# The rows of two attentions' bfloat16 parts laid under each other by DMA inside SBUF in place of copies on ScalarE and VectorE

## The chip, the cores and the metric

The kernel runs on one core of one Trainium2 chip. The metric is the device time of one execution in microseconds; three executions of the kernel before were timed, and a further one was profiled.

## The reference

Eight batch elements of 512 tokens with 128 channels pass four layers, each an attention and a feed-forward part, each behind a layer norm that is scaled and shifted per element (adaLN), each added to the stream with a gate. Weights and input are float32. The change touches the two softmax attentions alone.

```python
for l, (attn, ffn) in enumerate(layers):              # l = 0..3; x is [8, 512, 128]
    sa, ca, ga, sb, cb, gb = modulation(l)
    x = x + ga * attn(layernorm(x) * (1 + ca) + sa)
    x = x + gb * ffn(layernorm(x) * (1 + cb) + sb)

def L2_attn(x):                                       # 16 heads of 8 channels, causal
    q, k, v = split(x @ w_qkv + b_qkv)
    p = softmax(where(causal, q @ k.T / sqrt(8), -inf))
    return concat_heads(p @ v) @ w_out + b_out

def L3_attn(x):                                       # 8 heads of 16 channels
    xn = (x - mean) * rsqrt(var + 1e-5) * gamma + beta
    p = softmax((xn @ Wq + bq) @ (xn @ Wk + bk).T / 4)
    return sum_over_the_8_heads(p @ v_wide)           # after a reshape that mixes the axes
```

## The kernel before, in words

A batch element is held with its 128 channels on the partitions and its 512 tokens in the free dimension. Its way is cut in two halves. The first half is the load of x, ln1, a0 (L0's attention), ln2, f0, ln3, a1 (L1's attention, with decays and scans), ln4, f1; the second half is ln5, a2 (L2's attention), ln6, f2, ln7, ln8, a3 (L3's attention), ln9, f3, and the store. The first half of element 0 runs alone; then a loop of seven rounds runs the first half of element b+1 together with the second half of element b; then the second half of the last element runs alone.

Each engine has one program. Each half is a generator for each engine that yields a due time (`when(stage, phase)`) ahead of a piece of work; `interleave` takes whichever of the two halves is due earlier. So the order on every engine is fixed when the program is built: an engine that waits for a semaphore holds back all that is queued behind it, of both halves. SyncE's program is written out for all eight elements: it issues the loads of x, the load of L3's mask, and the store of the result, with a wait ahead of each. GpSimd only masks the diagonal blocks of a2.

Both attentions work on query and key as sums of three bfloat16 parts each, so that TensorE can form float32-like scores from bfloat16 products. `att_parts_dve` makes the parts on VectorE in three steps: cast `qf` and `kf` to bfloat16 (`q_part[j]`, `k_part[j]`, lines 1160 and 1161, which raise `att_parts`), then subtract the parts from `qf` and `kf` (lines 1164 and 1165). The three parts of one group of 32 channels must then lie under each other on 96 partitions: `part_rows[which][g]`, g = 0 to 3, holds part j on the partitions 32j to 32j+31, a move across partitions of 32 x 512 elements for each of 24 places (two operands, four groups, three parts). Line 1153 on ScalarE copies the first two parts of the query, lines 1168 and 1169 on VectorE the third part of the query and all parts of the key. TensorE then waits for both (`att_rowsA`, `att_rowsD`) ahead of the first of its stack matmuls (line 1195 in a2, line 1199 in a3): sixteen steps that gather from `part_rows` the products' order into PSUM banks 3 to 6, out of which ScalarE (line 1276) and VectorE (line 1327) evict the query's and key's stacks in turn. Then come the scores (line 1258), their maxima (line 1337 in a2, line 1340 in a3), and the rest of the softmax.

Around the stacks, in the loop: in a2's neighbourhood the other half is in ln1 and a0. VectorE's lines 389 and 391 finish ln1 between the steps of `att_parts_dve`, behind ScalarE's rstd (lines 379 and 382), and line 428 is TensorE's first matmul of a0. In a3's neighbourhood the other half is in a1: VectorE's lines 880 to 890 are queued behind the parts, ScalarE's lines 801 to 808 between the two groups of line 1153, and TensorE's transposes at line 702 stand among the stack matmuls.

Of the kernel before, what the change touches and what calls it, by code (L numbers as in the profile page):

```python
# [92 lines left out]
def earlier_table():  # L93
# [16 lines left out]
    "a1_m": 5, "a1_x": 5, "a1_q": 7, "a1_lvl": 6, "a1_lvl_e": 6, "a1_sd": 4, "a1_dm": 4, "a1_st": 3, "a1_st_new": 3, "a1_a64": 2, "a1_a32": 4,  # L110
    "a1_diagA": 2, "a1_diagV": 2,
    "f1_ab": 4, "f1_sp": 4, "f1_sc": 4, "f1_in": 4, "f1_a": 4, "f1_th": 4, "f1_hid": 4,
    "att_s": 96, "att_max": 96, "att_t": 96, "att_exp": 96, "att_low": 64, "att_pv": 96, "att_parts": 6, "att_rowsA": 2, "att_rowsD": 2,
    "att_stack": 32, "att_stA": 16, "att_stD": 16, "att_pm": 12, "att_m": 12, "att_mrow": 12, "att_o": 4, "att_log": 4, "att_den": 2, "att_norm": 2,
    "f2_rows": 2, "f2_g": 8, "f2_th": 8, "f2_aw": 8, "f2_sum": 4, "f2_wd": 4, "f2_z": 2, "f2_zc": 2,
    "f3_s": 4, "f3_p": 4, "f3_smx": 4, "f3_pt": 2, "f3_ptc": 2,
# [70 lines left out]
def build(nc, d, out):  # L187

    with ExitStack() as ctx:
# [955 lines left out]
        def loop_at(stage, n, part):  # L1145
            return when(stage, LOOP + (n + part) * STEP[stage])

        def att_rows_act(act, it, a, stage):
            for j in range(2):
                yield when(stage, 4.5 + 2.5 * j)  # L1150
                act.wait_ge(sem("att_parts"), at(it, "att_parts", 3 * a + j + 1))
                for g in range(4):
                    i = nc.scalar.activation(part_rows[0][g][32 * j:32 * j + 32], q_part[j][32 * g:32 * g + 32], ACT.Copy)  # L1153
            i.then_inc(sem("att_rowsA"), 1)

        def att_parts_dve(dve, it, a, qf, kf, stage):

            for j in range(3):
                yield when(stage, 3.5 + 2.5 * j)
                nc.vector.tensor_copy(q_part[j], qf)  # L1160
                nc.vector.tensor_copy(k_part[j], kf).then_inc(sem("att_parts"), 1)  # L1161
                dve.wait_ge(sem("att_parts"), at(it, "att_parts", 3 * a + j + 1))
                if j < 2:
                    nc.vector.tensor_tensor(qf, qf, q_part[j], ALU.subtract)
                    nc.vector.tensor_tensor(kf, kf, k_part[j], ALU.subtract).then_inc(sem("vector2"), 1)
                for g in range(4):
                    if j == 2:
                        nc.vector.tensor_copy(part_rows[0][g][32 * j:32 * j + 32], q_part[j][32 * g:32 * g + 32])
                    i = nc.vector.tensor_copy(part_rows[1][g][32 * j:32 * j + 32], k_part[j][32 * g:32 * g + 32])
                if j < 2:  # L1170
                    dve.wait_ge(sem("vector2"), step(it, "vector2"))
            i.then_inc(sem("att_rowsD"), 1)

        def value_at(width, p, half, j):

# [3 lines left out]
        def att_pe(pe, it, width, a, value_copy, stage):  # L1179
            causal = width == 8  # L1180
            steps, ub, pb = steps_of(width), 64 * a, 8 * a
            for e in range(16):
                which, s = e % 2, e // 2
                if e % 4 == 0:
                    yield when(stage, 11 + 0.3 * e)
                if e == 0:
                    pe.wait_ge(sem("att_rowsA"), at(it, "att_rowsA", a + 1))
                    pe.wait_ge(sem("att_rowsD"), at(it, "att_rowsD", a + 1))
                elif e >= 4:
                    evicted = ("att_stA", "att_stD")[which]  # L1190
                    pe.wait_ge(sem(evicted), at(it, evicted, 8 * a + s - 1))
                if causal:
                    for half in range(2):
                        c = 256 * which + 64 * (s % 4)
                        i = nc.tensor.matmul(ps[3 + e % 4][64 * half:64 * half + 64, :], stack_rows[0:96, 0, c:c + 64], part_rows[which][s // 4 + 2 * half],  # L1195
                                             start=True, stop=True, tile_position=(0, 64 * half))
                else:
                    c = 256 * which + 128 * (s % 2)
                    i = nc.tensor.matmul(ps[3 + e % 4][:], stack_rows[0:96, 1, c:c + 128], part_rows[which][s // 2], start=True, stop=True)  # L1199
                i.then_inc(sem("att_stack"), 1)  # L1200
# [196 lines left out]
        def a2_act(act, it):  # L1397
            yield when("a2", 0)
            act.wait_ge(sem("ln_h2"), at(it, "ln_h2", 1))
            act.wait_ge(sem("x_saved"), at(it, "x_saved", 16))  # L1400
            att_ones_act(act, it, 4, k("head8")).then_inc(sem("a2_ones"), 1)
            yield from att_rows_act(act, it, 0, "a2")
            yield from att_act(act, it, 8, 0, "a2")

        def a2_dve(dve, it):
# [215 lines left out]
        def a3_act(act, it):  # L1621
            yield when("a3", 0)
            act.wait_ge(sem("ln_h2"), at(it, "ln_h2", 4))
            att_ones_act(act, it, 2, k("head16")).then_inc(sem("a3_ones"), 1)
            yield from att_rows_act(act, it, 1, "a3")
            yield from att_act(act, it, 16, 1, "a3")
            yield when("a3", LOOP + 26 * STEP["a3"] + 1.5)
            act.wait_ge(sem("a3_ot"), at(it, "a3_ot"))
# [430 lines left out]
        def _(sync):  # L2059
# [11 lines left out]
            for b in range(B):  # L2071
                if b + 2 < B:
                    sync.wait_ge(sem("x_used"), at(b + 1, "x_used"))
                    load_x(b + 2)
                sync.wait_ge(sem("ln_x2"), at(b, "ln_x2", 1))
                sync.dma_start(msk, d["L3_ffn_attention_mask"][min(b, MB - 1), 0].rearrange("(t p) c -> p t c", p=128)).then_inc(sem("mask_in"), 16)
                sync.wait_ge(sem("x_fin"), at(b, "x_fin"))
                sync.dma_start(out[b].rearrange("(t p) c -> p t c", p=128), x_fin.rearrange("p (t c) -> p t c", t=NT)).then_inc(sem("x_saved"), 16)
            sync.wait_ge(sem("x_saved"), 16 * (B + 1))
# [211 lines left out]
```

## Time and profile before

| | |
|---|---|
| median of 3 runs | 3630.02 us (3612.72 to 3641.99) |
| the profiled execution | 3639.97 us |
| its span, from the first instruction to the last | 3638.2 us |
| mean granted TensorE clock in the span | 0.754 of full |
| busy: TensorE matmul | 2784.7 us, 77% |
| busy: VectorE | 2004.1 us, 55% |
| busy: ScalarE | 1247.6 us, 34% |
| busy: GpSimd | 148.8 us, 4% |
| all DMA queues, share of 16 engines | 2.3% |

PE is TensorE's matmuls, PEld its weight loads, DVE VectorE, ACT ScalarE, POOL GpSimd, SP SyncE; SPq is SyncE's DMA queue. Times in the views are microseconds from the start of the span unless marked ns. "Idle before" is the time that an engine stood still ahead of an instruction, followed by the one whose end let it go. A busy share is a mean over stages with different limits, and idle time of an engine that nothing waits for costs nothing.

### The profile page before, as it was taken

The page shows a single profiled execution, that of the slowest core. Times are in us where ns is not written, and L with a number is a line of the kernel's source. Part 1 is how long each engine was busy: PE and PEld are TensorE (multiplying, and loading weights), DVE is VectorE, ACT ScalarE, POOL GpSimd, SP SyncE. Part 2 cuts the span into 40 slices and gives each one's busy share as a digit, 9 for nine tenths or more (in the row PEclk, how much of TensorE's full clock was granted, in tenths as well). Part 3 has the DMA queues.
Part 4 walks back from the last instruction along what each step waited for, and adds up shares of the span by engine and source line. Part 5 has one row for each costly group of instructions (what it writes and reads, how often), then busy time and mean ns, then how long its engine had stood idle before and what let it go on. Part 6 is the DMA issues. An engine that isn't in the chain of part 4 may idle for free.

```text
span 3638.2 us, 46974 instructions
## 1 busy us (share of the span) xinstructions
PE 2784.7 (77%) x14570; PEld 1343.0 (37%) x14570; DVE 2004.1 (55%) x4990; ACT 1247.6 (34%) x2472; POOL 148.8 (4%) x516
## 2 busy tenths in 40 slices
PE   3667878878777887778877787877877778777776
PEld 2432433424333243433434343432433324342223
DVE  2445375563755547554565646555475554756464
ACT  0323333333333324333242333333333332433332
POOL 0001000010000100001000010001000010000100
PEclk7667778677786787767877778867778678776786
DMA  4000000000000000000000000000000000000000
GB/s 153 1 4 1 13 1 1 7 1 12 1 1 7 1 12 1 1 7 1 12 1 1 7 13 0 1 7 1 12 1 1 4 1 12 1 1 3 12 1 3
DMA packets 19310, 29.25 MB, mean 8 GB/s; under 512 B 3348, under 2 KB 13537, under 8 KB 18402
## 3 DMA queue, kind: packets, MB, share of 16 engines
q1 hardware_dynamic: 19042, 25.96, 2.0%
q8 instruction: 134, 2.20, 0.2%
q14 instruction: 134, 1.10, 0.1%
HBM read 23.86 MB, written 2.10 MB: 7 GB/s over the span
## 4 chain that ended last, share of the span: by engine, by line
PE 55%; DVE 25%; issue 10%; ACT 8%; SPq 1%; DVEq 1%; DMA 0%; ACTq 0%
PE bank L1233 7%; PE bank L1258 4%; PE bank L1212 2%; PE bank L363 2%; PE bank L1216 2%; PE bank L555 2%; DVE bank L1337 2%; DVE sq L389 2%; PE bank L531 1%; DVE small L1340 1%; PE bank L1053 1%; PE bank L1447 1%; PE bank L538 1%; PE bank L1195 1%; PE bank L1243 1%
## 5 line engine op out<-in xcount | busy, mean ns | idle before, releaser
L1287 ACT ACTIVATE wide<-bank 128x512 f32<-128x512 f32 (+3 forms) x768 | 335.0, 489 | 594.7 <-PE bank L1216 593.0
L1233 PE MATMUL bank<-wide 128*64 128x512 f32 (+3 forms) x1536 | 382.4, 588 | 13.2 <-issue 13.2
L1258 PE MATMUL bank<-tiles 128*128 128x512 bf16 (+4 forms) x768 | 260.0, 405 | 163.7 <-DVE small L1337 86.7
L1337 DVE CUSTOM_DVE_ANT_0 bank<-bank,const 128x128 f32<-128x128 f32 (+3 forms) x512 | 248.8, 507 | 226.4 <-PE bank L1258 212.0
L1310 POOL TENSOR_SCALAR_AFFINE_SELECT wide<-wide 128x128 f32<-128x128 f32 x512 | 148.6, 299 | 3256.0 <-ACT wide L1287 3250.7
L1340 DVE TENSOR_REDUCE small<-bank 128x1 f32<-128x512 f32 x256 | 165.7, 686 | 119.8 <-PE bank L1258 115.2
L1212 PE MATMUL bank<-tiles 128*128 128x512 bf16 (+4 forms) x768 | 198.4, 371 | 26.4 <-ACT wide L1287 22.0
L1258 PEld LDWEIGHTS bank<-tiles 64*128 64x128 bf16 (+1 forms) x768 | 63.4, 100 | 390.4 <-DVE small L1337 179.2
L1199 PE MATMUL bank<-wide,stack_rows 96*128 96x512 bf16 x128 | 56.4, 605 | 115.1 <-ACT wide L1153 70.6
L1296 ACT ACTIVATE max_rows<-bank 128x512 bf16<-128x512 f32 x96 | 57.6, 600 | 250.6 <-PE bank L1243 250.6
L389 DVE TENSOR_TENSOR sq<-bank,rstd 128x256 f32<-128x256 f32 x144 | 60.6, 421 | 147.1 <-ACT rstd L382 146.0
L1216 PE MATMUL bank<-max_rows,minus_max 32*128 32x512 bf16 (+3 forms) x768 | 141.4, 365 | 0.0
L1327 DVE CAST tiles<-bank 128x512 bf16<-128x512 f32 x128 | 85.0, 688 | 84.8 <-PE bank L1195 70.6
L1276 ACT ACTIVATE tiles<-bank 128x512 bf16<-128x512 f32 x128 | 75.4, 597 | 163.6 <-PE bank L1195 96.5
L1233 PEld LDWEIGHTS bank<-wide 128*64 128x64 f32 x1536 | 88.7, 151 | 99.4 <-issue 78.2
L1560 DVE SCALAR_TENSOR_TENSOR wide<-wide,bank 128x512 f32<-128x512 f32 x64 | 44.0, 687 | 141.7 <-ACT wide L1522 139.9
L1212 PEld LDWEIGHTS bank<-tiles 64*128 64x128 bf16 (+1 forms) x768 | 58.7, 99 | 133.0 <-ACT wide L1287 80.3
L1153 ACT ACTIVATE wide<-tiles 32x512 bf16<-32x512 bf16 x128 | 80.4, 628 | 62.2 <-DVE tiles L1161 60.7
L367 PE MATMUL bank<-sq,const 128*128 128x256 f32 x288 | 90.7, 443 | 10.4 <-ACT sq L374 9.4
L1522 ACT ACTIVATE wide<-bank 128x512 f32<-128x512 f32 x64 | 37.4, 596 | 170.2 <-PE bank L1452 170.1
L374 ACT ACTIVATE sq<-bank 128x256 f32<-128x256 f32 x144 | 51.0, 383 | 129.7 <-PE bank L363 125.5
L363 PE MATMUL bank<-X,const 128*128 128x256 f32 x224 | 74.3, 461 | 19.9 <-DVE X L1418 13.1
(467 smaller groups left out, 5223.2 us busy)
## 6 DMA issues: line engine op xcount, KB each, us to landing
wide<-in_L_ffn_attention_mask SPq DMA_DIRECT2D x8, 1024.0 KB, 5.1
f<-in_L_ffn_f SPq DMA_DIRECT2D x1, 2048.0 KB
f<-in_f_down SPq DMA_DIRECT2D x1, 2048.0 KB
x_tok<-in_L_attn_x SPq DMA_DIRECT2D x8, 256.0 KB, 3.3
out<-tiles SPq DMA_DIRECT2D x8, 256.0 KB, 2.7
tiles<-in_f_raw SPq DMA_DIRECT2D x1, 1728.0 KB
wide<-in_wmod SPq DMA_DIRECT2D x1, 1536.0 KB
const<-in_const SPq DMA_DIRECT2D x1, 1445.5 KB
```

The costliest lines, as they stand in the source:

```text
L363: nc.tensor.matmul(b[v], k("center"), src[:, half_of(v)], start=True, stop=True).then_inc(sem(f"ln_mean{th}"), 1)
L367: nc.tensor.matmul(b[2 + v], mean_m, s[:, half_of(v)], start=True, stop=True).then_inc(sem(f"ln_var{th}"), 1)
L389: nc.vector.tensor_tensor(s[:, half_of(v)], b[v], r[:, half_of(v)], ALU.mult).then_inc(sem(own), 1)
L1212: nc.tensor.matmul(ps[T_BANK[half]][:, o:T], k_stack[s][r, 128 * j:128 * j + 128], q_stack[s][r, o:T], start=True, stop=False, tile_positi ...
L1216: nc.tensor.matmul(ps[T_BANK[half]][:, o:T], minus_max[r, :], max_rows[r, p % 2, o:T], start=False, stop=True, tile_position=(r.start, 0), ...
L1233: nc.tensor.matmul(ps[7][64 * half:64 * half + 64, o:T], values[:, c:c + 64], exps[:, (2 * v + half) % 8, o:T], start=v % (steps // 2) == ...
L1258: nc.tensor.matmul(ps[S_BANK[half]][:, 0:L], q_stack[s][r, 128 * i:128 * i + 128], k_stack[s][r, 0:L], start=True, stop=True, tile_positio ...
L1287: nc.scalar.activation(exps[:, e % 8, o:T], ps[T_BANK[half]][:, o:T], ACT.Exp).then_inc(sem("att_exp"), 1)
L1310: nc.gpsimd.affine_select(exps[:, e % 8, o:o + 128], exps[:, e % 8, o:o + 128], [[1, 128]], ALU.is_ge, 0.0, base=0, channel_multiplier=-1) ...
L1327: nc.vector.tensor_copy(k_stack[s], ps[3 + (2 * s + 1) % 4][:]).then_inc(sem("att_stD"), 1)
L1337: nc.vector.tensor_tensor_reduce(ps[S_BANK[half]][:, 0:L], ps[S_BANK[half]][:, 0:L], k("causal")[:, T - L:T], 1.0, -3.0e38, ALU.add, ALU.m ...
L1340: nc.vector.tensor_reduce(top, ps[S_BANK[half]][:], AX.X, ALU.max).then_inc(sem("att_max"), 1)
```

## The change

The copies at lines 1153, 1168 and 1169 are taken out, with the generator `att_rows_act` and its two signals. SyncE issues 24 DMAs of 32 partitions by 1 KB for each attention, in three groups of eight, each group behind its step's `att_parts`; they run from SBUF to SBUF and all count on one semaphore, `att_rows`. TensorE waits for all 24 (24 x 16 = 384) ahead of its first stack matmul. In SyncE's program the group for a2 stands behind the load of x, the group for a3 behind the load of the mask. The casts, the subtractions, the stacks and everything behind them are as before.

```diff
@@ -110,7 +110,7 @@
     "a1_m": 5, "a1_x": 5, "a1_q": 7, "a1_lvl": 6, "a1_lvl_e": 6, "a1_sd": 4, "a1_dm": 4, "a1_st": 3, "a1_st_new": 3, "a1_a64": 2, "a1_a32": 4,
     "a1_diagA": 2, "a1_diagV": 2,
     "f1_ab": 4, "f1_sp": 4, "f1_sc": 4, "f1_in": 4, "f1_a": 4, "f1_th": 4, "f1_hid": 4,
-    "att_s": 96, "att_max": 96, "att_t": 96, "att_exp": 96, "att_low": 64, "att_pv": 96, "att_parts": 6, "att_rowsA": 2, "att_rowsD": 2,
+    "att_s": 96, "att_max": 96, "att_t": 96, "att_exp": 96, "att_low": 64, "att_pv": 96, "att_parts": 6, "att_rows": 768,
     "att_stack": 32, "att_stA": 16, "att_stD": 16, "att_pm": 12, "att_m": 12, "att_mrow": 12, "att_o": 4, "att_log": 4, "att_den": 2, "att_norm": 2,
     "f2_rows": 2, "f2_g": 8, "f2_th": 8, "f2_aw": 8, "f2_sum": 4, "f2_wd": 4, "f2_z": 2, "f2_zc": 2,
     "f3_s": 4, "f3_p": 4, "f3_smx": 4, "f3_pt": 2, "f3_ptc": 2,
@@ -1145,14 +1145,6 @@
         def loop_at(stage, n, part):
             return when(stage, LOOP + (n + part) * STEP[stage])
 
-        def att_rows_act(act, it, a, stage):
-            for j in range(2):
-                yield when(stage, 4.5 + 2.5 * j)
-                act.wait_ge(sem("att_parts"), at(it, "att_parts", 3 * a + j + 1))
-                for g in range(4):
-                    i = nc.scalar.activation(part_rows[0][g][32 * j:32 * j + 32], q_part[j][32 * g:32 * g + 32], ACT.Copy)
-            i.then_inc(sem("att_rowsA"), 1)
-
         def att_parts_dve(dve, it, a, qf, kf, stage):
 
             for j in range(3):
@@ -1163,13 +1155,14 @@
                 if j < 2:
                     nc.vector.tensor_tensor(qf, qf, q_part[j], ALU.subtract)
                     nc.vector.tensor_tensor(kf, kf, k_part[j], ALU.subtract).then_inc(sem("vector2"), 1)
-                for g in range(4):
-                    if j == 2:
-                        nc.vector.tensor_copy(part_rows[0][g][32 * j:32 * j + 32], q_part[j][32 * g:32 * g + 32])
-                    i = nc.vector.tensor_copy(part_rows[1][g][32 * j:32 * j + 32], k_part[j][32 * g:32 * g + 32])
-                if j < 2:
                     dve.wait_ge(sem("vector2"), step(it, "vector2"))
-            i.then_inc(sem("att_rowsD"), 1)
+
+        def att_rows(sync, b, a):
+            for j in range(3):
+                sync.wait_ge(sem("att_parts"), at(b, "att_parts", 3 * a + j + 1))
+                for which, part in enumerate((q_part, k_part)):
+                    for g in range(4):
+                        sync.dma_start(part_rows[which][g][32 * j:32 * j + 32], part[j][32 * g:32 * g + 32]).then_inc(sem("att_rows"), 16)
 
         def value_at(width, p, half, j):
 
@@ -1184,8 +1177,7 @@
                 if e % 4 == 0:
                     yield when(stage, 11 + 0.3 * e)
                 if e == 0:
-                    pe.wait_ge(sem("att_rowsA"), at(it, "att_rowsA", a + 1))
-                    pe.wait_ge(sem("att_rowsD"), at(it, "att_rowsD", a + 1))
+                    pe.wait_ge(sem("att_rows"), at(it, "att_rows", 384 * a + 384))
                 elif e >= 4:
                     evicted = ("att_stA", "att_stD")[which]
                     pe.wait_ge(sem(evicted), at(it, evicted, 8 * a + s - 1))
@@ -1399,7 +1391,6 @@
             act.wait_ge(sem("ln_h2"), at(it, "ln_h2", 1))
             act.wait_ge(sem("x_saved"), at(it, "x_saved", 16))
             att_ones_act(act, it, 4, k("head8")).then_inc(sem("a2_ones"), 1)
-            yield from att_rows_act(act, it, 0, "a2")
             yield from att_act(act, it, 8, 0, "a2")
 
         def a2_dve(dve, it):
@@ -1622,7 +1613,6 @@
             yield when("a3", 0)
             act.wait_ge(sem("ln_h2"), at(it, "ln_h2", 4))
             att_ones_act(act, it, 2, k("head16")).then_inc(sem("a3_ones"), 1)
-            yield from att_rows_act(act, it, 1, "a3")
             yield from att_act(act, it, 16, 1, "a3")
             yield when("a3", LOOP + 26 * STEP["a3"] + 1.5)
             act.wait_ge(sem("a3_ot"), at(it, "a3_ot"))
@@ -2072,8 +2062,10 @@
                 if b + 2 < B:
                     sync.wait_ge(sem("x_used"), at(b + 1, "x_used"))
                     load_x(b + 2)
+                att_rows(sync, b, 0)
                 sync.wait_ge(sem("ln_x2"), at(b, "ln_x2", 1))
                 sync.dma_start(msk, d["L3_ffn_attention_mask"][min(b, MB - 1), 0].rearrange("(t p) c -> p t c", p=128)).then_inc(sem("mask_in"), 16)
+                att_rows(sync, b, 1)
                 sync.wait_ge(sem("x_fin"), at(b, "x_fin"))
                 sync.dma_start(out[b].rearrange("(t p) c -> p t c", p=128), x_fin.rearrange("p (t c) -> p t c", t=NT)).then_inc(sem("x_saved"), 16)
             sync.wait_ge(sem("x_saved"), 16 * (B + 1))
```

## Rows read from the trace of the kernel before

**Rows 1.** the page's chain that ended last, shares of the span by engine.

```profile
PE 55%; DVE 25%; issue 10%; ACT 8%; SPq 1%; DVEq 1%; DMA 0%; ACTq 0%
```

**Rows 2.** the view of waits: engine line waited for: us in total, times, longest us.

```profile
PE bank L1199 <- ACT wide L1153: 70.6, 7, 10.1
...
PE bank L428 <- DVE hp L391: 31.6, 8, 4.3
```

**Rows 3.** one line, L1169: duration ns min/median/max, first and last start us, forms.

```profile
L1169 DVE COPY wide<-tiles x192: 273/281/286, 261.8 to 3504.0; 32x512 bf16<-32x512 bf16 x192
```

**Rows 4.** timeline, second round, a2: start us, us, engine line op out<-in xcount [idle before <-releaser].

```profile
703.06 0.42 DVE L1161 CAST tiles<-rstd 128x512 bf16<-128x512 f32 x1
...
707.15 0.71 ACT L382 ACTIVATE rstd<-rstd 128x256 f32<-128x256 f32 x2
...
708.02 1.18 DVE L1169 COPY wide<-tiles 32x512 bf16<-32x512 bf16 x4
709.21 0.42 DVE L389 TENSOR_TENSOR sq<-bank,rstd 128x256 f32<-128x256 f32 x1
...
710.92 2.08 PE L428 MATMUL bank<-hp,wq 128*128 128x512 f32 x2 [4.18 <-DVE hp L391]
...
721.83 6.27 PE L1195 MATMUL bank<-wide,stack_rows 96*64 96x512 bf16 x32
```

**Rows 5.** the same columns, the same round, a3.

```profile
946.43 0.42 DVE L1161 CAST tiles<-rstd 128x512 bf16<-128x512 f32 x1
...
953.11 2.55 ACT L1153 ACTIVATE wide<-tiles 32x512 bf16<-32x512 bf16 x4
...
955.41 0.69 DVE L880 TENSOR_TENSOR tiles<-tiles 128x512 f32<-128x512 f32 x1
...
955.71 2.31 PE L1199 MATMUL bank<-wide,stack_rows 96*128 96x512 bf16 x5 [10.09 <-ACT wide L1153]
...
962.63 2.08 DVE L1327 CAST tiles<-bank 128x512 bf16<-128x512 f32 x3
...
964.63 1.06 PE L702 MATMUL bank<-const,tiles 128*128 128x128 f32 x4
...
969.77 0.59 PE L1258 MATMUL bank<-tiles 128*128 128x512 bf16 x2 [0.88 <-DVE tiles L1327]
```

**Rows 6.** the same columns, the last second half, a2 and a3 beyond the loop.

```profile
3309.90 0.42 DVE L1161 CAST tiles<-rstd 128x512 bf16<-128x512 f32 x1
...
3318.99 6.31 PE L1195 MATMUL bank<-wide,stack_rows 96*64 96x512 bf16 x32 [4.77 <-DVE wide L1169]
...
3495.38 0.42 DVE L1161 CAST tiles<-rstd 128x512 bf16<-128x512 f32 x1
...
3504.47 5.94 PE L1199 MATMUL bank<-wide,stack_rows 96*128 96x512 bf16 x16 [6.96 <-DVE wide L1169]
...
3511.31 0.59 PE L1258 MATMUL bank<-tiles 128*128 128x512 bf16 x2 [0.89 <-DVE tiles L1327]
```

**Rows 7.** the same columns, SyncE's queue at the start.

```profile
2.18 0.71 SPq L2061 DMA_DIRECT2D wide<-in_vectors  x1
...
7.46 0.46 SPq L2061 DMA_DIRECT2D wide<-in_c_rows  x1
7.96 0.42 SPq L2061 DMA_DIRECT2D w1mix<-in_L_attn_time_maa_w  x1
8.43 0.90 SPq L2061 DMA_DIRECT2D w2mix<-in_L_attn_time_maa_w  x2
```

**Rows 8.** one line, L2078, the store of the output: durations ns, and landing.

```profile
L2078 SPq DMA_DIRECT2D out<-tiles x8: 383/384/388, 691.4 to 3635.6; - x8
...
DMA to landing us min/median/max: 2.3/2.7/2.8
```

**Rows 9.** stretches of a2: busy us (x instructions) by engine, PEclk, DMA share, GB/s.

```profile
705.00:707.00 2.00, 1.74 (x6) 0.85 (x5) 1.91 (x6) 1.74 (x4) 0.00 (x0) 0.68 0.00 0
...
713.00:722.00 9.00, 9.00 (x19) 3.80 (x19) 0.68 (x3) 0.00 (x0) 0.00 (x0) 0.50 0.00 0
```

## The prediction

> **What bounds the kernel now.** I read first the chain of waits that ended last [rows 1]: TensorE holds 55% of it, VectorE 25%, ScalarE 8%, and the DMA queue of SyncE 1%. Every engine walks one written order that mixes the first half of one batch element with the second half of the one before; so a wait on TensorE holds back everything behind it, and what counts is where TensorE stands still around the two edits. The sums of waits [rows 2] name two such places, each met in all seven rounds of the loop. In L3's attention ("a3") TensorE waits 10.1 us a round for ScalarE's row copies at L1153 (70.6 us in seven waits). In L2's ("a2") no wait of the stacks shows: there it waits up to 4.3 us at L428, in the *other* half's ln1 and a0, for VectorE's h at L391 (31.6 us in eight waits, one of them ahead of the loop).
>
> The timelines show why. In a2 [rows 4] VectorE makes four copies of the second part's rows from 708.02 to 709.20; only then does it take up L389 of ln1, whose input ScalarE had finished by about 707.5 (L382: two halves in 0.71 us from 707.15). TensorE starts L428 at 710.92, stays busy, and comes to the stacks at 721.83, long after the rows lie there. In a3 [rows 5] nothing of the other half is queued between the projections and the stacks: TensorE stands for 10.09 us, from 945.6 to 955.71. It is released by ScalarE's second group of copies, which ends at 955.66; VectorE's own rows end just before L880 at 955.41, so there are two writers, nearly equal. After five stack matmuls, at 958.0, it stops again until VectorE begins to evict at 962.63 (L1327), for VectorE has 7.1 us of a1, from L880 on, queued ahead of that. Beyond the loop, in the last element's second half [rows 6], rows and stacks follow each other directly: from the end of the first parts (3310.32 and 3495.80, each start plus 0.42) to the first stack matmul it takes 8.67 us in both attentions.
>
> **What is removed.** Per attention eight ScalarE copies, four in 2.55 us [rows 5], and sixteen VectorE copies of 281 ns (twelve of them at L1169 [rows 3], four at L1168). As busy time that is 16 attentions x (5.1 + 4.5) us = 154 us, but nearly all of it lies beside other work, so I count only the two places above and the tail.
>
> a2 in the loop: two groups of four copies at 1.18 us lie ahead of L389. Without them VectorE is through with the second parts near 709.20 - 2.36 = 706.85, before ScalarE's rstd at 707.5, and starts L389 near 707.55 instead of 709.21. What is late next is that rstd. L428, and all that TensorE does after it, moves up 1.65 us: 7 x 1.65 = 11.6 us gained, if the rows are there when TensorE gets to the stacks, now at 720.2.
>
> a3 in the loop: sixteen copies of 0.281 us, overlapped a little, are 4.2 us, and VectorE has the third parts ready at 955.41 - 4.2 = 951.2 and its a1 block (7.1 us) ended near 958.4 instead of 962.6. ScalarE's a1 work behind its first four copies comes some 2.5 us earlier too. What is late next is the DMAs.
>
> **What is added.** 24 DMAs of 32 KB per attention, all from SyncE, three groups of eight behind the three `att_parts` waits. The trace of before has no copy from SBUF to SBUF, so its price is bounded by the nearest rows. Issue: a transfer of 32 rows of 512 bytes (c_rows) holds the queue 0.46 us and the next load (w1mix) begins 0.50 us after it began, the one behind that 0.47 us later; the two w2mix loads, the second of 32 rows, take 0.90 us together [rows 7]. I take 0.48 us from start to start, the rows nearest in shape. The low end is the store of the output, 0.384 us [rows 8] and a gap of 0.04, 0.42; the high end the load of the vectors, 0.71 us [rows 7] and the same gap, 0.75. Landing: the output store, eight times larger, lands 2.3 to 2.8 us after its issue [rows 8]; I take 2.3. The groups overlap: eight issues take 3.8 us, and the third parts are ready 4.4 us (a3) to 6.6 us (a2) after the first, before the 16 issues ahead of them are through. So the rows are complete, from the end of the first parts, after 0.1 (the wait) + 23 x 0.48 + 2.3 = 13.4 us; 12.1 us at the low end, 19.7 at the high one.
>
> The Trainium skill, "DMA: Bandwidth & Descriptors", section "Issuing engines are not separate DMA queues", says that a sequencer's time to initiate a DMA is usually small relative to the DMA itself. Here the rows say 0.4 to 0.5 us against 2.3, which is small for one, yet 24 in a row on one queue are 11 us, five times the landing. By the page only the landing behind the last parts would count; by the rows the queue does. I keep to the rows and give the page's case a chance among the rivals.
>
> Set into the three places:
> - a2 in the loop: 703.48 + 13.4 = 716.9, and TensorE arrives at 720.2. The cover is a0's matmuls, which hold TensorE to the stacks; 3.3 us of it are left. If it were gone, the 1.65 us would go first. The third group waits for parts that ln1 (1.7 us, L389 to L428) delays to about 710.1, but SyncE is still at its sixteenth issue then (about 711).
> - a3 in the loop: 946.85 + 13.4 = 960.25 for the first stack matmul, 4.5 us later than now, but VectorE is free by then (958.4) and evicts at once. In the tail, where evictions run unhindered, the first score matmul (L1258) comes 6.84 us after the first stack matmul [rows 6]; the loop has L702 among the stacks, which takes 1.06 us [rows 5] beside evictions that go on: 0 to 1.06 us more, say 0.6. So L1258 starts at 960.25 + 7.45 = 967.7 instead of 969.77: 2.1 us gained a round, 14.5 us in seven.
> - tail: 13.4 instead of 8.67 us in either attention, with nothing to hide it: 2 x 4.7 = 9.4 us lost.
>
> Other queues: SyncE's order puts a2's rows behind the load of x, which is issued at the round's start, and a3's behind the mask's load, which is issued at the end of a2; both are through when the parts come. Behind a3's rows stands only the store of the output at the round's end. ScalarE and VectorE lose a signal each and get no new wait; TensorE has one wait in place of two. These cost nothing.
>
> **The sum.** -11.6 - 14.5 + 9.4 = -16.7 us. The profiled execution took 3639.97 us with a span of 3638.2 (the rest lies around it), and the median of the three runs is 3630.02, 0.3% lower. The same difference from the median gives 3613 us, 0.5% faster. The three runs spread by 0.8%, so 1% is about what a measurement of this kernel can tell from no change.
>
> **Rivals.**
> 1. *The queue is quicker than its rows.* At 0.42 us an issue a3 starts the stacks at 958.9 and gains 3.4 us x 7 = 23.9, and the tail loses 2 x 3.4: in all -11.6 - 23.9 + 6.8 = -29 us, 3601. If only the landing counts, the rows are there 2.3 us after the third parts, VectorE's a1 block becomes the bound of a3 (gain 4.2 us, the 7.1 us from its first eviction to L1258 as now), and the tail has its rows after 4.35 + 2.3 = 6.65 us instead of 8.67, 2.0 us gained in each attention: -11.6 - 29.4 - 4 = -45 us, 3585. This last is what the page's sentence would make of it. For: the queue has nothing else to do then. Against: no transfer of many rows has an issue under 0.38 us. Chance 0.25.
> 2. *The queue is slower, and the stacks wait for it.* The point from which it decides is 0.56 us an issue: a3's gain is then gone but for 0.2 us, the tail loses 13.2 us, and the sum is zero. At the vectors' 0.75 us a3's stacks start at 966.5 and lose 4.2 us a round (29), a2's at 723.1 lose 1.3 (9), and the tail 22: +60 us, 3690. For: no row of before has this kind of copy, and the 0.71 us was also a transfer of few short rows. Against: the other transfers of such rows. Chance 0.14, half of it over 1%.
> 3. *TensorE's clock comes back earlier.* In a2 the granted clock is 0.68 of full from 705 to 707, and 0.50 (1.2 GHz) from 713 to 722, though TensorE is busy there from 710.92 on [rows 9]. If the shorter standstill (2.6 us instead of 4.2) kept it at 2.4 GHz, a0's 10.9 us would halve: 7 x 5.4 = 38 us more, 3575. Against: the clock fell while TensorE was still busy, before the standstill. Chance 0.05. In a3 the longer standstill can cost little, for the stacks there run at half clock already and are paced by evictions.
> 4. *The shifts are absorbed* by a later wait that doesn't move, and the tail alone counts: 3630 to 3640. Against: both places are on TensorE's one order, and the other engines follow it. Chance 0.10.
>
> **How the numbers follow.** The forecast, issues of 0.44 to 0.52 us, has 0.46; its own range, by the same working, is 3606 to 3622. With rivals 1, 2 and 4 and the spread of the runs the range is 3585 to 3645; what lies outside is the clock, the slow half of rival 2 and some of the quickest end. Faster by over 1% (below 3594): the landing-bound part of rival 1, the clock, and the runs' spread, 0.19. Slower by over 1%: 0.08. Within 1%: 0.73.
>
> **What would show it.** In the changed kernel's profile: no L1153, L1168, L1169; 384 small DMAs of some 0.45 us on SyncE, in trains of 24 that last about 11 us without a pause; in a2's timeline L428 some 1.7 us sooner after VectorE's first casts, with no wait at the stacks; in a3 a TensorE wait of about 14.5 us that ends on a DMA, and no second wait for the evictions; in the tail waits of a DMA 4.7 us longer than the copies. The prediction is wrong if trains are much shorter or longer than 11 us, if landing is not near 2.3 us, or if TensorE's clock in a0 is not at half.

## The result, and the profile after

The changed kernel takes 3652.84 us (median of seven runs, 3646.78 to 3658.14), the kernel before, run beside it, 3631.98 us (seven runs, 3612.72 to 3641.99): a ratio of 1.0065, with a 95% interval from 1.0039 to 1.0090. Forecast were 3613 us and a range of 3585 to 3645; the change costs about 21 us instead of bringing 17. The profiled execution has a span of 3656.4 us, against 3638.2.

The chain that ended last and the DMA issues, from the changed kernel's page (it answers to [rows 1]):

```profile
PE 53%; DVE 22%; issue 10%; ACT 7%; SPq 5%; another core or an unknown queue 1%; DMA 1%; DVEq 1%; ACTq 0%
...
wide<-tiles SPq DMA_DIRECT2D x384, 32.0 KB, 1.9
```

VectorE and ScalarE hold 4% less of the chain between them, and SyncE's queue, with 1% before, now 5%. The busy time came off as worked out (VectorE 1937.5 us against 2004.1, ScalarE 1166.8 against 1247.6: 147 us, forecast 154), and the kernel still became slower: nearly all of it was time beside other work, and what took its place is on the path.

The view of waits of the changed kernel (columns as in [rows 2]):

```profile
PE bank L1191 <- DMA wide<-tiles: 139.3, 8, 18.2
...
PE bank L428 <- DVE hp L391: 20.9, 8, 2.7
...
PE bank L1187 <- DMA wide<-tiles: 17.0, 4, 12.5
```

L1191 is a3's stack matmul (L1199 before), L1187 that of a2 (L1195). TensorE's wait ahead of a3's stacks was 10.1 us a round, for ScalarE's copies; it is 17.4 on average (seven rounds and the tail), for a DMA. The wait at L428 shrank by 10.7 us, close to the 11.6 forecast. A third one is new: a2's stacks wait for a DMA, 12.5 us in the tail and 4.5 us in three rounds of the loop, where before the rows lay there long ahead.

The view of the one line that issues the DMAs, L1165 (duration in ns, minimum, median, maximum; it answers to [rows 3] and to the prices taken from [rows 7, 8]):

```profile
L1165 SPq DMA_DIRECT2D wide<-tiles x384: 507/590/1248, 263.1 to 3518.2; - x192
...
DMA to landing us min/median/max: 1.8/1.9/2.6
```

The timeline of the changed kernel: second round, a2 (it answers to [rows 4]); the same round, a3 [rows 5]; the last element's second half, a2 and a3 [rows 6]:

```profile
701.37 0.43 DVE L1152 CAST tiles<-sq 128x512 bf16<-128x512 f32 x1
...
702.16 15.07 SPq L1165 DMA_DIRECT2D wide<-tiles  x24
...
706.53 0.42 DVE L389 TENSOR_TENSOR sq<-bank,rstd 128x256 f32<-128x256 f32 x1 [0.94 <-ACT rstd L382]
...
708.24 2.07 PE L428 MATMUL bank<-hp,wq 128*128 128x512 f32 x2 [2.56 <-DVE hp L391]
...
718.00 1.22 PE L432 MATMUL bank<-bias_row,const 1*128 1x256 f32 x2
...
719.15 6.41 PE L1187 MATMUL bank<-wide,stack_rows 96*64 96x512 bf16 x32
...
940.67 0.43 DVE L1152 CAST tiles<-sq 128x512 bf16<-128x512 f32 x1
...
941.46 15.16 SPq L1165 DMA_DIRECT2D wide<-tiles  x24
...
952.29 0.69 DVE L890 SCALAR_TENSOR_TENSOR tiles<-sq,bank 128x512 f32<-128x512 f32 x1
...
957.97 3.59 PE L1191 MATMUL bank<-wide,stack_rows 96*128 96x512 bf16 x8 [17.77 <-DMA wide<-tiles]
...
962.21 2.78 PE L1191 MATMUL bank<-wide,stack_rows 96*128 96x512 bf16 x8
...
966.10 0.38 PE L1250 MATMUL bank<-tiles 128*128 128x512 bf16 x1 [1.11 <-DVE tiles L1319]
...
3310.79 0.43 DVE L1152 CAST tiles<-sq 128x512 bf16<-128x512 f32 x1
...
3328.00 6.05 PE L1187 MATMUL bank<-wide,stack_rows 96*64 96x512 bf16 x32 [12.54 <-DMA wide<-tiles]
...
3502.98 0.43 DVE L1152 CAST tiles<-sq 128x512 bf16<-128x512 f32 x1
...
3520.17 6.71 PE L1191 MATMUL bank<-wide,stack_rows 96*128 96x512 bf16 x16 [14.68 <-DMA wide<-tiles]
...
3528.01 0.38 PE L1250 MATMUL bank<-tiles 128*128 128x512 bf16 x1 [1.13 <-DVE tiles L1319]
```

I count from the start of the first cast, q's part. In the changed kernel that is L1152; in the kernel before it is L1160, 0.34 us ahead of the L1161 shown in [rows 4 and 5]:

```profile
702.72 0.43 DVE L1160 CAST tiles<-sq 128x512 bf16<-128x512 f32 x1
...
946.09 0.43 DVE L1160 CAST tiles<-sq 128x512 bf16<-128x512 f32 x1
```

In the windows shown a train of 24 issues lasts 15.1 us without a pause: (15.07 - 0.59) / 23 = 0.63 us from start to start. The last DMA lands some 17 us after the first cast, and in all four windows the first stack matmul starts at 17.2 to 17.8 us, whatever else goes on. In a2 VectorE takes up L389 straight behind ScalarE's rstd and L428 starts at 6.87 us (before 8.20). In this round the stacks follow TensorE's own work without a gap: L432 runs until 719.22 and L1187 starts at 719.15, 17.77 us after the first cast. In the three rounds that waited, L428 started at 6.06 us, TensorE was ready for the stacks at about 16.3 us, and stood for 1.2 to 1.6 us until the last DMA had landed. In a3 VectorE has ended its a1 block at 952.98, five microseconds before the first stack matmul; no second wait for evictions is left, but the first score matmul (L1250) starts at 25.43 us, where it was 23.68.

All sixteen places of a kernel can be summed in this way. The table takes from each timeline the stretch from the first cast of the parts to the end of the last stack matmul (in a3 above 962.21 + 2.78 - 940.67 = 24.32 us; 22.81 before) and adds up seven rounds of a2, seven of a3 and both attentions of the tail. The last columns set the difference of these sums beside the measured ratio, times 3632 us.

| kernel | a2, 7 rounds | a3, 7 rounds | tail | sum | sum against before | ratio x 3632 against before |
|---|---|---|---|---|---|---|
| before | 177.5 | 159.8 | 31.1 | 368.4 | | |
| after | 172.2 | 170.5 | 47.1 | 389.9 | +21.5 | +23.6 |
| e1, 12 wider DMAs | 162.2 | 132.4 | 33.0 | 327.6 | -40.8 | -27.2 |
| e2, two queues | 161.8 | 134.7 | 37.4 | 333.9 | -34.5 | -25.1 |
| e3, no rows laid | 159.0 | 131.7 | 22.9 | 313.6 | -54.8 | -55.6 |
| e5, source in HBM | 156.7 | 145.1 | 38.8 | 340.6 | -27.8 | -11.3 |
| e6, a2 alone | 169.1 | 160.5 | 38.9 | 368.5 | +0.1 | +26.5 |
| e7, a3 alone | 176.8 | 170.8 | 38.9 | 386.5 | +18.1 | +2.5 |
| e8, 32 DMAs | 202.1 | 201.2 | 57.3 | 460.6 | +92.2 | +86.8 |
| e9, tail alone | 177.7 | 160.2 | 47.0 | 384.9 | +16.5 | +15.6 |
| e10, loop alone | 169.5 | 171.1 | 31.6 | 372.2 | +3.8 | +4.7 |

So by this table the loss lies at the two edits: -5.2 us in a2, +10.7 in a3, +16.0 in the tail.

### The profile page after: what moved, and what is told of

Read it like the earlier page. It is cut to its first block, busy times and chain, and to the rows that moved or that the text cites. A ratio compares the mean times of both kernels' runs of the same rounds, so it can differ in the third digit from the quotient of the medians.

```text
span 3656.4 us, 46885 instructions
## 1 busy us (share of the span) xinstructions
PE 2770.9 (76%) x14516; PEld 1346.0 (37%) x14570; DVE 1937.5 (53%) x4734; ACT 1166.8 (32%) x2344; POOL 149.9 (4%) x516
## 4 chain that ended last, share of the span: by engine, by line
PE 53%; DVE 22%; issue 10%; ACT 7%; SPq 5%; another core or an unknown queue 1%; DMA 1%; DVEq 1%; ACTq 0%
PE bank L1225 7%; SPq L1165 4%; PE bank L1250 3%; PE bank L1204 2%; PE bank L1208 2%; PE bank L363 2%; PE bank L555 2%; DVE bank L1329 2%; DVE sq L389 1%; DVE small L1332 1%; PE bank L538 1%; PE bank L531 1%; PE bank L367 1%; PE bank L1053 1%; PE bank L1438 1%
## 5 line engine op out<-in xcount | busy, mean ns | idle before, releaser
L1250 PE MATMUL bank<-tiles 128*128 128x512 bf16 (+4 forms) x730 | 246.7, 401 | 167.7 <-DVE small L1329 86.1
L1204 PE MATMUL bank<-tiles 128*128 128x512 bf16 (+4 forms) x760 | 197.7, 372 | 28.9 <-ACT wide L1279 25.6
L1250 PEld LDWEIGHTS bank<-tiles 64*128 64x128 bf16 (+1 forms) x768 | 63.8, 100 | 382.6 <-DVE small L1329 177.3
L1191 PE MATMUL bank<-wide,stack_rows 96*128 96x512 bf16 x128 | 50.8, 547 | 139.9 <-DMA wide<-tiles 139.3
L389 DVE TENSOR_TENSOR sq<-bank,rstd 128x256 f32<-128x256 f32 x144 | 60.5, 420 | 154.3 <-ACT rstd L382 152.9
L367 PE MATMUL bank<-sq,const 128*128 128x256 f32 x288 | 92.1, 448 | 15.7 <-ACT sq L374 14.7
L1513 ACT ACTIVATE wide<-bank 128x512 f32<-128x512 f32 x64 | 37.5, 597 | 169.5 <-PE bank L1443 169.5
L379 ACT ACTIVATE rstd<-bank,const 128x256 f32<-128x256 f32 x144 | 62.8, 474 | 56.4 <-PE bank L367 55.7
```

Source lines behind the costliest of these rows:

```text
L367: nc.tensor.matmul(b[2 + v], mean_m, s[:, half_of(v)], start=True, stop=True).then_inc(sem(f"ln_var{th}"), 1)
L389: nc.vector.tensor_tensor(s[:, half_of(v)], b[v], r[:, half_of(v)], ALU.mult).then_inc(sem(own), 1)
L1204: nc.tensor.matmul(ps[T_BANK[half]][:, o:T], k_stack[s][r, 128 * j:128 * j + 128], q_stack[s][r, o:T], start=True, stop=False, tile_positi ...
L1250: nc.tensor.matmul(ps[S_BANK[half]][:, 0:L], q_stack[s][r, 128 * i:128 * i + 128], k_stack[s][r, 0:L], start=True, stop=True, tile_positio ...
```

## The experiments

The theory: one issue of this kind of DMA costs 0.63 us of its queue, above the 0.56 us from which the prediction's second rival decides, and so the train of 24 sets when the stacks start. Rivals: the landing, or the bytes, set it (then fewer issues of the same bytes wouldn't help); the landing is short but something else of the DMAs disturbs the kernel; the copies taken away were worth nothing in any case. Of each edit the deciding lines are shown; the rest of it, and what stands for "...", is left out.

**e1: half the issues, the same bytes.** One DMA carries the rows of q and of k (32 x 2 x 512), 12 of 64 KB per attention.

```diff
-   for which, part in enumerate((q_part, k_part)):
-       for g in range(4):
-           sync.dma_start(part_rows[which][g][32 * j:32 * j + 32], part[j][32 * g:32 * g + 32])...
+   for g in range(4):
+       sync.dma_start(rows_wg[32 * j:32 * j + 32, :, g, :], parts_bf[32 * g:32 * g + 32, :, j, :])...
```

> One DMA carries the query's and the key's block of 32 rows, 12 DMAs of 64 KB in place of 24 of 32 KB. Theory Q (the loss is the train of issues on SyncE's one queue, about 0.63 us for each DMA whatever it carries): 12 issues of 0.63 to 0.75 us, rows complete some 9.7 us after the first parts in place of 16.6; a3 gains about 4 us a round against the kernel before (28), a2 1.2 to 1.65 (10), the tail loses about 1 us twice: 3632 - 36 = 3596 us, ratio 0.990 to the kernel before. Rival R (the time goes with rows, bytes and landings, not with issues): an issue takes twice as long, 1.2 to 1.3 us, and the time stays at the changed kernel's 3653, ratio 1.006. Rival S (the loss is a side effect of the moved work on clock or order): less than half of the gain, 3635 or more.

Measured: 3608.63 us, ratio 0.9925 (0.9903 to 0.9947): faster than both kernels, by three quarters of the 36 us expected. Its timeline in the second round's a3 (L1193 are the stacks, L1321 VectorE's evictions, L1252 the first scores):

```profile
927.58 0.43 DVE L1152 CAST tiles<-sq 128x512 bf16<-128x512 f32 x1
...
928.37 7.63 SPq L1167 DMA_DIRECT2D wide<-tiles  x12
...
937.52 2.32 PE L1193 MATMUL bank<-wide,stack_rows 96*128 96x512 bf16 x5 [10.41 <-DMA wide<-tiles]
...
940.02 2.09 DVE L1321 CAST tiles<-bank 128x512 bf16<-128x512 f32 x3
...
947.76 0.63 PE L1252 MATMUL bank<-tiles 128*128 128x512 bf16 x1 [1.26 <-DVE tiles L1321]
```

An issue costs the same with twice the bytes, (7.63 - 0.60) / 11 = 0.64 us, and the train is half as long. The rows are there before VectorE is free to evict (940.02), and from there the first score matmul follows in 7.74 us: here VectorE's a1 block is the bound (e3 below ends at the same time without any rows).

**e2: the third group of eight from ScalarE's queue**, the other sixteen from SyncE's.

```diff
+   act.wait_ge(sem("att_parts"), at(it, "att_parts", 3 * a + 3))
+   for which, part in enumerate((q_part, k_part)):
+       for g in range(4):
+           act.dma_start(part_rows[which][g][64:96], part[2][32 * g:32 * g + 32])...
```

> The same 24 DMAs of 32 KB, but the third part's eight are issued from ScalarE's queue. Theory Q: 16 issues on SyncE, rows complete 0.1 + 15 x 0.63 + 1.9 = 11.5 us after the first parts; ScalarE's eight begin 4.4 us after them in a3 and end sooner (10.8). a3 gains 3.9 us a round (27), a2 about 10 in all, the tail loses 2 x 2.9: 3632 - 31 = 3601 us, ratio 0.991. Rival R (DMA engines or landings): the same bytes and counts, 3653, ratio 1.006. Rival S: 3635 or more.

Measured: 3612.35 us, ratio 0.9931 (0.9909 to 0.9954). Its timeline, the same place:

```profile
934.11 0.43 DVE L1152 CAST tiles<-sq 128x512 bf16<-128x512 f32 x1
...
934.90 10.23 SPq L1165 DMA_DIRECT2D wide<-tiles  x16
...
939.15 5.03 ACTq L1172 DMA_DIRECT2D wide<-tiles  x8
...
946.68 3.59 PE L1198 MATMUL bank<-wide,stack_rows 96*128 96x512 bf16 x8 [13.02 <-DMA wide<-tiles]
```

The two queues issue beside each other at their own pace: 5.03 us for eight, and 10.23 us for sixteen where their count gives 15 x 0.633 + 0.59 = 10.1. The same DMAs with the same bytes on two sequencers start the stacks at 12.57 us instead of 17.3. It is the issuing that takes the time, not the transport.

**e3: no rows are laid**; the stacks read a constant table and wait for the third parts.

```diff
-   pe.wait_ge(sem("att_rows"), at(it, "att_rows", 384 * a + 384))
+   pe.wait_ge(sem("att_parts"), at(it, "att_parts", 3 * a + 3))
```

> Nothing lays the rows: no copies, no DMAs; the stack matmuls read a constant table of the same shape in place of the rows and wait for the third parts alone, so the attentions' values are not computed. It shows what the rows cost at most. Theory Q: a2 gains 1.65 us a round (11.6), a3 is bound by VectorE's a1 block and gains 4.2 (29), the tail gains 4.3 us twice (8.6): 3632 - 50 = 3582 us, ratio 0.986; then the changed kernel loses 70 us to its train. Rival S (something else in the change costs the time): 3610 or more.

Measured: 3578.9 us, ratio 0.9847 (0.9817 to 0.9878). Laying rows costs 1.5% by the copies and 2.2% by 24 DMAs; this is the floor for any way of laying them that leaves the rest of the program as it is. Its timeline, second round, a3:

```profile
918.64 0.43 DVE L1152 CAST tiles<-sq 128x512 bf16<-128x512 f32 x1
...
933.94 3.62 PE L1185 MATMUL bank<-stack_rows 96*128 96x512 bf16 x8
```

a3 ends 18.92 us after the first cast in six rounds of seven, and in all seven of e1, so in the loop twelve DMAs are already free there. In a2 too: TensorE comes to the stacks by itself at 16.1 to 17.8 us in six rounds, as in e1, and the 3.2 us by which the seven are shorter than e1's lie in the last round alone, where the granted clock from L428 to the stacks was 0.71 (0.50 to 0.54 in the others). Ten of e1's remaining 14 us are in the tail, where nothing hides a train.

**e4: the shape of the DMA differs from one batch element to the next** (one profiled execution, read for its issues alone).

```diff
+   if b == 1:   dst, src = part_rows[which][g][32 * j:32 * j + 16], part[j][32 * g:32 * g + 16]
+   elif b == 2: dst, src = dst[:, 0:256], src[:, 0:256]
+   elif b == 3: dst, src = rows_f32[...], d["L3_ffn_w1"][32 * g:32 * g + 32, 0:256]
+   elif b == 4: dst, src = rows12[64 * (i % 2):64 * (i % 2) + 64, i // 2, :], part[j][64 * (g % 2):64 * (g % 2) + 64]
+   elif b == 5: dst, src = rows12[32 * (i % 4):32 * (i % 4) + 32, 2 * (i // 4):2 * (i // 4) + 2, :], parts_bf[...]
+   elif b == 6: dst, src = rows_f32[..., 0:128], d["L0_attn_x"][b][32 * g:32 * g + 32]
```

> What sets the price of an issue: the shape of the 24 DMAs differs by batch element, and the stack matmuls read a constant table in place of the rows, so the output is not the reference's. Elements 0 and 7: as in the changed kernel (32 rows of 1 KB, SBUF to SBUF). 1: 16 rows. 2: rows of 512 bytes. 3: the source in HBM. 4: 64 rows. 5: 32 rows of two pieces of 1 KB. 6: 32 rows of 512 bytes that lie together in HBM, as the c_rows load of the kernel before. Theory Q with a price per instruction: 0.63 us from start to start in 0, 1, 2, 4, 5 and 7, and 0.48 in 3 and 6 if the second end in SBUF is what costs. Rival, a price per row: about 0.5 in 1, 0.8 or more in 4 and 5, 0.63 in 2 and 3. Rival, a price per byte: 0.5 in 2, 0.9 in 4 and 5.

Its timeline of SyncE's queue, one train of 24 for each of the elements 0 to 6, in this order, all from a2:

```profile
264.07 15.36 SPq L1183 DMA_DIRECT2D wide<-tiles  x24
...
698.82 15.17 SPq L1183 DMA_DIRECT2D wide<-tiles  x24
...
1132.05 15.43 SPq L1183 DMA_DIRECT2D wide<-tiles  x24
...
1562.11 11.89 SPq L1183 DMA_DIRECT2D wide<-in_L_ffn_w  x24
...
1992.84 15.79 SPq L1183 DMA_DIRECT2D wide<-tiles  x24
...
2425.64 15.44 SPq L1183 DMA_DIRECT2D wide<-tiles  x24
...
2862.44 11.29 SPq L1183 DMA_DIRECT2D wide<-in_L_attn_x  x24
```

32 rows of 1 KB, 16 rows, rows of 512 bytes, 64 rows, two pieces a row: 15.2 to 15.8 us each. Only the two trains whose source is in HBM are shorter, 11.3 and 11.9 us. The view of the one line gives the duration of a single issue:

```profile
L1183 SPq DMA_DIRECT2D wide<-tiles x288: 461/591/1175, 264.1 to 3504.3; - x144
L1183 SPq DMA_DIRECT2D wide<-in_L_ffn_w x48: 310/421/1106, 1562.1 to 1812.9; - x48
L1183 SPq DMA_DIRECT2D wide<-in_L_attn_x x48: 311/421/693, 2862.4 to 3110.1; - x48
```

Among these shapes the price goes by the instruction, not by its rows or bytes: 0.59 us with both ends in SBUF and 0.42 with the source in HBM. From start to start the median of a train is 0.632 to 0.639 us with both ends in SBUF and 0.463 to 0.464 with the source in HBM. The prediction's 0.48 was near for the kind of transfer it was read from, and wrong for this one.

**e5: all 384 DMAs from HBM**, in shape and bytes as those of the change; the stacks read a constant table.

```diff
-   sync.dma_start(part_rows[which][g][32 * j:32 * j + 32], part[j][32 * g:32 * g + 32])...
+   sync.dma_start(rows_f32[32 * j:32 * j + 32, 4 * which + g, :], d["L3_ffn_w1"][32 * g:32 * g + 32, 0:256])...
```

> The changed kernel with only the price of an issue altered: the 24 DMAs of 32 rows of 1 KB read a weight in HBM in place of the parts, and the stack matmuls read a constant table, so the output is not the reference's; waits, order, count, rows and bytes are those of the changed kernel. Theory P (the forecast's steps hold, only its price of 0.48 us was wrong for two ends in SBUF): at 0.464 us from start to start the stacks of a3 end about 20.7 us after the first parts in the loop (22.8 before, 24.3 in the changed kernel), those of the tail about 19.4 (15.5 before, 23.6 changed), a2's at 22.4 to 24.2 (25.4 before, 24.2 changed): 3632 - 18 = 3614 us, ratio 0.995, faster. Rival N (the forecast's steps are wrong, a price of 0.46 loses too): ratio 1.000 or above.

Measured: 3626.69 us (twelve runs), ratio 0.9969 (0.9943 to 0.9994). Its timeline, second round, a3:

```profile
928.98 0.43 DVE L1152 CAST tiles<-sq 128x512 bf16<-128x512 f32 x1
...
929.77 11.27 SPq L1167 DMA_DIRECT2D wide<-in_L_ffn_w  x24
...
942.36 3.59 PE L1193 MATMUL bank<-stack_rows 96*128 96x512 bf16 x8 [13.85 <-DMA wide<-in_L_ffn_w]
...
950.63 0.38 PE L1252 MATMUL bank<-tiles 128*128 128x512 bf16 x1 [1.11 <-DVE tiles L1321]
```

With nearly the price that was taken, a3 goes as forecast: the table has -14.7 us for its seven rounds (forecast -14.5), and the sign of the whole turns, with an interval that ends just below 1. The agreement is partly luck: the first stack matmul comes after 13.4 us (forecast 14.2), the way from there to the first score matmul takes 8.27 us (forecast 7.45), and the two misses cancel in the 21.65 us to the first score matmul (forecast 967.7 - 946.09 = 21.6). The tail has +7.7 us (forecast +9.4). a2 has -20.8 us where -11.6 was forecast: in two of its rounds the granted clock from L428 to the stacks was 0.71 and 0.77 instead of 0.50 to 0.54, and these two end 20.96 and 18.59 us after the first cast, the other five at 22.4 to 24.2.

**e6 and e7: the change in one attention alone**, with the copies in the other.

```diff
-   for g in range(4):
+   for g in range(4) if a != 0 else ():      # e6: a2 by DMA; e7 has 1 for 0
```

> The change in L2's attention alone, L3's as in the kernel before. By the table of stretches of the changed kernel: the loop gains 5 us in a2, the tail loses 7.5 us there: 3632 + 2 = 3634, ratio 1.001. Rival (a2 carries the loss, its stacks now waiting for the train): +10 us or more, ratio 1.003 or above.

> The change in L3's attention alone, L2's as in the kernel before. By the table of stretches of the changed kernel: the loop loses 10.8 us in a3, the tail 8.5 us: 3632 + 19 = 3651, ratio 1.005. Rival (the loss is in a2): 3640 or less, ratio 1.002 or below.

Measured: e6 3660.26 us (eight runs), ratio 1.0073 (1.0046 to 1.0099); e7 3634.35 us (twelve runs, 3607.41 to 3658.43), ratio 1.0007 (0.9981 to 1.0033). Both expectations missed, and both whole times lie where the rivals were put, which lay the loss on a2. Place by place the table says otherwise, with +0.1 and +18.1 us, about what was expected: e6's a2 stretches are 1.2 us shorter a round and 7.5 us longer in the tail, much as in the changed kernel. Together the two whole times make +0.80%, which agrees with the changed kernel's +0.65% within the intervals; it is their division that contradicts the table. Part of the 26 us of e6 can be seen where no edit reaches: from the start to the first cast of the first a2 it takes 266.2 us in its profile and 259.8 in that of before, and the mean granted clock of the profiles is 0.746 in e6, 0.756 in e7 and 0.754 before. Why e6 has the lower clock isn't shown. So whole times can't divide the loss between a2 and a3 here, and I don't rest anything on these two.

**e8: eight more DMAs per attention**, to a place that nobody reads; the stacks wait for all 32.

```diff
+   for e in range(8):
+       sync.dma_start(spare_rows[32 * (e % 4):32 * (e % 4) + 32, e // 4, :], q_part[0][32 * (e % 4):32 * (e % 4) + 32])...
```

> The changed kernel with eight more DMAs of the same shape behind each train (first query part to an unused place), and the stacks wait for all 32. Theory Q, now with the measured price: 8 x 0.633 = 5.1 us more per attention, in all sixteen: 81 us on the changed kernel, 3734 us, ratio to the kernel before 1.028; the first stack matmul 22.3 to 22.8 us after the first cast in both attentions. It is four times what the unchanged stretches between scatter by. Rival G (the changed kernel's loss is the granted clock of the stretches between, not the train): under 30 us more, ratio under 1.015.

Measured: 3713.07 us, ratio 1.0239 (1.0203 to 1.0275). Its timeline, second round, a3:

```profile
956.15 0.43 DVE L1152 CAST tiles<-sq 128x512 bf16<-128x512 f32 x1
...
956.93 15.09 SPq L1165 DMA_DIRECT2D wide<-tiles  x24
972.06 5.02 SPq L1168 DMA_DIRECT2D wide<-tiles  x8
...
978.44 3.60 PE L1194 MATMUL bank<-wide,stack_rows 96*128 96x512 bf16 x8 [22.76 <-DMA wide<-tiles]
```

The stacks move by 22.29 - 17.30 = 4.99 us for eight issues, 0.62 us each; the sum of the table moves by 70.7 us, 4.4 for each of sixteen trains. Against the changed kernel the whole moved by about 63 us (2.39% - 0.65%), of 81 expected and with rival G at under 30. Once the queue decides, an issue is paid for nearly in full.

**e9 and e10: the change in the last element's second half alone, and in the loop alone.**

```diff
+   def by_dma(it):
+       return isinstance(it, int)            # e9, the tail; e10: not isinstance(it, int)
```

> The change in the last element's second half alone, where no other half runs; all seven rounds of the loop as in the kernel before. By the stretches of the changed kernel the tail loses 7.5 us in a2 and 8.5 in a3: 3633 + 16 = 3649 us, ratio 1.0044, with the loop's clock undisturbed. Rival G: 3640 or less.

> The change in the seven rounds of the loop, the last element's second half with the copies of the kernel before. By the stretches: a3 loses 10.7 us, a2 gains 5.3: 3633 + 5 = 3638 us, ratio 1.0015; the stretches between may add or take some 20 us with the granted clock, which the sum doesn't hold. With e9 it should add up to the changed kernel's +21.

Measured: e9 3647.14 us (twelve runs, 3622.06 to 3672.88), ratio 1.0043 (1.0013 to 1.0073); e10 3633.03 us (twelve runs), ratio 1.0013 (0.9995 to 1.0032). Here the parts add up: 0.43% + 0.13% against 0.65%. By the table three quarters of the loss lie in the tail (+16.0 of +21.5 us), by e9's time 5 to 27 us; the loop, forecast at -26 us, gives no gain.

## Why the prediction was wrong

**The step that failed** is the issue price in "What is added": 0.48 us, "the rows nearest in shape". Those rows are loads from HBM; a DMA with both ends in SBUF holds the queue 0.63 us from start to start (L1165's view, e4, e8). The high end of the bounds, 0.75 us, did hold it, and so did rival 2, which named 0.56 us as the point of decision; it had a chance of 0.14. I took the rows nearest in shape (rows, bytes), and e4 shows that, among its shapes, the shape doesn't matter and the kind does. Rows of the kernel before that the prediction left out already spoke against a price by shape: its trace has loads of 128 rows at 0.33 to 0.37 us, under the 0.38 us that rival 1 calls the least for many rows, and one of 64 rows at 0.72 us.

How far this one number carries can be worked out by the prediction's own steps. With 0.633 us and the measured landing of 1.9 us the rows are complete 0.1 + 23 x 0.633 + 1.9 = 16.6 us after the end of the first parts (forecast 13.4). That gives a3 a first score matmul at 970.9 instead of 969.77, so 1.1 us lost a round, +7.6; the tail 2 x (16.6 - 8.67) = +15.8; a2 its rows at 720.04, just ahead of TensorE at 720.2, so still -11.6. In all +11.8 us instead of -16.7: three quarters of the way to the +21.5 measured at these places. So the price alone turns the sign, but 3630.02 + 11.8 = 3642 us is still inside the stated range; what carried the time beyond 3645 us are two smaller terms, a2 (6.4 us less gained, of which the first round below isn't the change's) and a3's way from the stacks to the scores (3.1 us more).

**The rest, term by term.**
- a2 in the loop, forecast -11.6, measured -5.2. The mechanism was right: L428 came 1.33 us sooner in the round shown and 1.3 to 2.2 us sooner in six of seven (forecast 1.65), and what was late next was the rstd. But of the cover of 3.3 us nothing was left: in the three rounds in which TensorE was at the stacks soonest it stood for the last DMA, in the other three it came no sooner than 17.77 us, and the six gain 1.1 us each. In the first round L428 came 1.0 us later and the stretch grew by 1.3 us. e9, whose loop is that of before, shows the same (26.47 us there, 26.45 here, 25.13 before), and e10, whose loop is the changed one, doesn't (24.19), so that part isn't the change's.
- a3 in the loop, forecast -14.5, measured +10.7. Beyond the price, the 7.45 us from the first stack matmul to the first score was too short: 8.13 us, and 8.27 in e5. The forecast took the tail's 6.84 us and added 0.6 for L702. But 6.84 didn't hold even in the tail: in the changed kernel's tail, with no L702 there, the same way takes 3528.01 - 3520.17 = 7.84 us, and its stacks took 6.71 us at a granted clock of 0.53, where they took 5.94 at 0.70 before. How much of the loop's 8.13 is L702's isn't separated. The cap by VectorE's a1 block, which rival 1 put at 4.2 us a round, is real: e1 and e3 both end a3 at 18.92 us, 3.9 below before.
- tail, forecast +9.4, measured +16.0 (15.8 by the price alone); e9 measured it by itself as +15.6 (interval 4.7 to 26.5).
- Nothing else: no wait for the mask or for x stands in the view of waits, before or after, and the granted clock gave no help in a2 (rival 3): from L428 to the stacks it was 0.50 to 0.54 in all seven rounds, 0.50 before.

The prediction weighed a sentence of the Trainium skill, "DMA: Bandwidth & Descriptors", section "Issuing engines are not separate DMA queues": that initiating a DMA usually takes little beside the DMA itself. For one DMA the trace agrees in part, with 0.59 us of issue against 1.9 us of landing; for a train it is the other way, with 15.1 us of issuing. By that section a second issuing engine saves only this sequencer time; e2 agrees, and here that time alone decided the sign (-0.69% instead of +0.65%).

**What stays open.** The sums at the edits and the whole times agree within 6 us for the changed kernel, e3, e8, e9 and e10, and differ by 9 to 26 us for e1, e2, e5, e6 and e7. Within e7 the longer runs are by and large those at the lower granted clock (3607.41 us at 0.760, 3658.43 at 0.750). What sets that clock from one kernel to the next wasn't controlled in any run; so that the measured 21 us equal the local 21.5 is partly fortunate, and a local gain of less than some 20 us can't safely be told by whole times here.

## What to carry to other kernels

Count the issues of a queue, not its bytes, when many small DMAs must be through before a matmul can start, and price an issue from a transfer whose ends lie in the same memories, or bound it well above its neighbours. When a train sets the start, merge its DMAs (e1: twelve wider ones make 0.75% faster what 24 make 0.65% slower) or split it over two queues (e2). Where two prices lie on either side of a break-even that one has worked out oneself, the break-even deserves more than a small chance.

## What was not expected of the hardware

An issue on SyncE's queue costs 0.17 us more when source and destination are both in SBUF (0.633 against 0.464 us from start to start), and neither 16, 32 or 64 rows, rows of 512 bytes or 1 KB, nor one or two pieces a row change that by more than 0.01 us (e4, e1). It is no price for every shape: among the loads at the start of the kernel before, single issues took 0.24 to 6.75 us, and no run here separates why.

The time of unchanged work moves more than the edits do. In e9 the loop is that of before; its rounds, from the end of one a3's stacks to the next, take 430.2, 430.1, 430.1, 440.2, 440.3 and 440.5 us, and those of the kernel before 440.9, 437.0, 436.9, 430.0, 430.1 and 436.9. A good part of it is TensorE's clock, which in one and the same piece of work is at one level or the other: in e9's three quick rounds the 128 matmuls of L538 take 3.88 us at a granted clock of 1.00 (2.4 GHz), in the three slow ones 6.99 us at 0.50 (1.2 GHz).
